# One SyncE issue moved ahead in the first step, and two weighting products moved from GpSimd to VectorE in the tail

## The diff under test

In step 0 SyncE issues `shift_rows(0, 1)` right behind `shift_rows(0, 0)`, ahead of `write_parts(1)`, `stack_k(1)` and `stack_q(1)`. In the tail VectorE weighs chunks 2 and 3 of group 6 (`weigh_late`), which GpSimd weighed before; `down` of these two chunks stands before `expert_in_T(7)`, and no longer behind `up(7, 0)` and `up(7, 1)`. Six of the filler transposes ahead of `expert_in_T` go, and two are added behind it.

```diff
             def step(f, a, p, q, abuf):
-                if at_start(a): shift_rows(a, 0, abuf)
+                if at_start(a):
+                    shift_rows(a, 0, abuf)
+                    shift_rows(a, 1, abuf)
                 if p is not None: write_parts(p, 1 - abuf)
                 if not at_start(a): shift_rows(a, 0, abuf)
                 if p is not None: stack_k(p, 1 - abuf)
-                shift_rows(a, 1, abuf)
+                if not at_start(a): shift_rows(a, 1, abuf)
                 if p is not None: stack_q(p, 1 - abuf)
...
+                    elif by_dve and 2 <= c < 2 + by_dve:
+                        pe.wait_ge(hv_sb, c - 1)
                     else:
-                        pe.wait_ge(hc_sb, SHARED * f + c + 1)
+                        pe.wait_ge(hc_sb, SHARED * f + c + 1 - by_dve)
...
             keep_clock(6, ps_st[1][:, 0:P])
             down(f - 1, (0, 1), 1 - last, f)
-            keep_clock(6, ps_st[1][:, 0:P])
+            down(f - 1, (2, 3), 1 - last, by_dve=2)
             expert_in_T(f)
-            keep_clock(3, ps_st[1][:, 0:P])
+            keep_clock(5, ps_st[1][:, 0:P])
             up(f, 0)
-            down(f - 1, (2,), 1 - last)
             router(f)
             up(f, 1)
-            down(f - 1, (3,), 1 - last)
             up(f, 2)
-            down(f - 1, (4,), 1 - last)
+            down(f - 1, (4,), 1 - last, by_dve=2)
...
+            def weigh_late(c):
+                dve.wait_ge(s_crep[0], 32 * (f - 1) + 32)
+                dve.wait_ge(hid_sb, NCH * (f - 1) + c + 1)
+                v.tensor_tensor(hid[:, 1 - last, c, :], hid[:, 1 - last, c, :], crep[:, c, :], ALU.mult).then_inc(hv_sb, 1)
+
             gate(f - 1, 8)
             hidden(f - 1, 8, 1 - last)
+            weigh_late(2)
+            weigh_late(3)
             x2_low(f)
...
-            for pair in range(1, PAIRS):
+            for pair in range(2, PAIRS):
                 weigh_experts(NG - 2, pair, (NG - 2) % 2)
```

More of the change, by code:

```diff
@@ L197, in xattn_moe_kernel @@
         seed0_sb, seed1_sb = sem("seed0_sb"), sem("seed1_sb")
-        nmr2_sb, minus_sb = sem("nmr2_sb"), sem("minus_sb")
+        nmr2_sb, minus_sb, hv_sb = sem("nmr2_sb"), sem("minus_sb"), sem("hv_sb")
         zero_sb, dve_pads, act_pads, pool_pads = (
@@ L529, in up, with down @@
                 last.then_inc(up_mm, 1)
-            def down(f, chunks, buf, out_product=None, weighted_sb=None):
+            def down(f, chunks, buf, out_product=None, weighted_sb=None, by_dve=0):
                 for c in chunks:
@@ L679, in _ @@
             down(f - 1, (0, 1), 1 - last, f)
-            keep_clock(6, ps_st[1][:, 0:P])
+            down(f - 1, (2, 3), 1 - last, by_dve=2)
             expert_in_T(f)
-            keep_clock(3, ps_st[1][:, 0:P])
+            keep_clock(5, ps_st[1][:, 0:P])
             up(f, 0)
-            down(f - 1, (2,), 1 - last)
             router(f)
             up(f, 1)
-            down(f - 1, (3,), 1 - last)
             up(f, 2)
-            down(f - 1, (4,), 1 - last)
+            down(f - 1, (4,), 1 - last, by_dve=2)
             up(f, 3)
-            down(f - 1, (5,), 1 - last)
+            down(f - 1, (5,), 1 - last, by_dve=2)
             up(f, 4)
-            down(f - 1, (6,), 1 - last)
+            down(f - 1, (6,), 1 - last, by_dve=2)
             weights_T_twice(f)
             up(f, 5)
-            down(f - 1, (7,), 1 - last)
+            down(f - 1, (7,), 1 - last, by_dve=2)
             pe.wait_ge(cwT_sb, f + 2)
```

## The computation

```python
x = x + attention(layernorm(x), ctx, ctx)       # softmax(Q K^T / sqrt(8) + bias[h]) V, then Wo
h = layernorm(x)
shared = silu(h @ Sg) * (h @ Su) @ Sd
cw = top-2 of softmax(h @ Wr), the rest zero
routed = sum over e of cw[:, e] * ((silu(h @ Wg[e]) * (h @ Wu[e])) @ Wd[e])
x = x + routed + shared
```

## Baseline

| | |
|---|---|
| time, median of 3 | 241.05 us |
| profiled execution | 241.2 us, span 239.4 us |
| busy: PE, DVE, ACT, POOL | 217.2, 174.7, 119.0, 75.4 us |
| chain that ended last | PE 46%, issue 29%, POOL 10%, DVE 5%, DMA 4% |
| granted clock | 0.9 or more in every fortieth of the span but the sixth (29.9 to 35.9 us), 0.5 there |
| 16 value products (L456) | 1.93 us from 32.33, 1.07 us from 38.32 |
| issue to landing, median | in_wd 4.9 us, x_all 3.3 us, stacks_sb<-qk_dram 3.3 us |
| wd, issued | at 32.35 us, once the Q stacks of group 1 have landed |
| ScalarE scales wd_sb (L821) | 43.10 to 44.25 us, the next x2n starts at 44.73 |

### Its profile

How to read it: one execution, slowest core, us unless ns; L and a number is a source line. 1 busy time by engine, 2 the same in 40 slices (tenths; PEclk the granted TensorE clock), 3 DMA queues, 4 the chain that set the end, 5 groups by cost and what they waited for, 6 DMA issues and landing times.

```text
span 239.4 us, 6083 instructions
## 1 busy us (share of the span) xinstructions
PE 217.2 (91%) x1942; PEld 177.2 (74%) x1942; DVE 174.7 (73%) x610; ACT 119.0 (50%) x283; POOL 75.4 (31%) x180
## 2 busy tenths in 40 slices
PE   2989387888999999999999999999999989989995
PEld 2667244676789788887888787887897779868985
DVE  4689504699579966996799678967896689654791
ACT  8475423647443654366336633574446434753420
POOL 2510002401193109410770068014900390029000
PEclk9999959999999999999999999999999999999999
DMA  5553566032704170144314340335032700160000
GB/s 155 164 93 103 133 162 233 4 100 51 175 1 104 52 181 17 57 95 124 77 43 103 92 107 4 96 96 149 3 101 58 191 0 4 50 154 1 1 25 22
DMA packets 13079, 20.24 MB, mean 85 GB/s; under 512 B 2800, under 2 KB 9440, under 8 KB 12544
## 3 DMA queue, kind: packets, MB, share of 16 engines
q1 hardware_dynamic: 12624, 18.77, 30.3%
q10 hardware_dynamic: 432, 1.19, 1.5%
HBM read 16.03 MB, written 3.78 MB: 83 GB/s over the span
## 4 chain that ended last, share of the span: by engine, by line
PE 46%; issue 29%; POOL 10%; DVE 5%; DMA 4%; ACT 3%; SPq 0%; DVEq 0%; POOLq 0%; ACTq 0%
PE ps_m L549 9%; PE ps_up L523 8%; POOL hid L1315 6%; PE ps_pv L456 5%; PE ps_st L437 4%; PE ps_up L528 4%; DVE nmax L975 3%; PE ps_pv L463 3%; PE ps_s L379 2%; DMA stacks_sb<-qk_dram 2%; PE ps_st L491 2%; PE ps_st L397 1%; DMA ident<-in_c_ident 1%; PE ps_m L478 1%; ACT probs L747 1%
## 5 line engine op out<-in xcount | busy, mean ns | idle before, releaser
L799 ACT ACTIVATE th<-ps_up 128x256 f32<-128x256 f32 x72 | 27.7, 384 | 39.0 <-PE ps_up L528 38.5
L747 ACT ACTIVATE probs<-ps_st 128x512 f32<-128x512 f32 x64 | 36.8, 592 | 16.9 <-PE ps_st L437 16.7
L549 PE MATMUL ps_m<-wd_sb,hid 128*128 128x128 f32 x288 | 44.8, 283 | 0.0
L975 DVE TENSOR_REDUCE nmax<-ps_s 128x4 f32<-128x512 f32 x64 | 42.0, 680 | 0.8 <-issue 0.4
L1079 DVE SCALAR_TENSOR_TENSOR tg<-th,ps_up 128x256 f32<-128x256 f32 x72 | 29.7, 413 | 13.3 <-ACT th L799 12.5
L1315 POOL TENSOR_TENSOR hid<-hid,crep 128x256 f32<-128x256 f32 x56 | 39.1, 729 | 0.2 <-issue 0.2
L549 PEld LDWEIGHTS ps_m<-wd_sb,hid 128*128 128x128 f32 x288 | 37.6, 191 | 1.0
L1085 DVE TENSOR_TENSOR hid<-tg,ps_up 128x256 f32<-128x256 f32 x72 | 29.7, 412 | 1.0
L523 PE MATMUL ps_up<-x_hi,wg_hi 128*128 128x256 f32 x72 | 26.6, 369 | 0.4 <-ACT x_hi L780 0.2
L437 PE MATMUL ps_st<-stacks_sb 98*128 98x128 f16 x256 | 25.6, 224 | 0.4 <-DMA stacks_sb<-nmT 0.3
L1279 POOL TENSOR_TENSOR ve<-mv,eps_sb 128x1 f32<-128x1 f32 x16 | 3.0, 191 | 71.5 <-DVE mv L1026 71.5
(11 more groups left out here) (147 smaller groups left out, 446.6 us busy)
## 6 DMA issues: line engine op xcount, KB each, us to landing
crep<-cw_dram SPq DMA_DIRECT2D x28, 256.0 KB, 4.6
stacks_sb<-qk_dram SPq DMA_DIRECT2D x32, 128.0 KB, 3.3
qk_dram<-qk_parts SPq DMA_DIRECT2D x16, 128.0 KB, 1.8
out_y<-x_all SPq DMA_DIRECT2D x8, 128.0 KB, 4.6
wg_sb<-in_wgT ACTq DMA_DIRECT2D x1, 576.0 KB, 3.5
wu_sb<-in_wuT ACTq DMA_DIRECT2D x1, 576.0 KB, 3.3
wd_sb<-in_wd SPq DMA_DIRECT2D x1, 576.0 KB, 4.9
x_all<-in_x SPq DMA_DIRECT2D x2, 256.0 KB, 3.3
```

What stands on the lines that cost most here:

```text
L549: last = mm(ps_dn[:, b * P:(b + 1) * P], hid[:, buf, c, b * P:(b + 1) * P], wd_sb[:, c, :], start=(c == 0 and b == 0), stop=(c == SHARED), ...
L747: fn(probs[:, b, g * HG * P:(g + 1) * HG * P], scores_bank(a, g)[:], ACT.Exp).then_inc(exp_sb, 1)
L799: fn(th[:, c % 2, :], ps_up[c % 2][:, 0, :], ACT.Tanh, scale=0.5).then_inc(tanh_sb, 1)
L975: v.tensor_reduce(nmax[:, b, HG * g:HG * g + HG], ps_s[g % 2][:].rearrange("p (h j) -> p h j", h=HG), AX_X, ALU.max, negate=True).then_inc ...
```

## Forecast, written ahead of the run

First step bound by TensorE's wait for late-issued shift rows, later steps by TensorE's own order of work, the tail not by TensorE. Sum: 241.05 - 5.3 + 0.1 = 235.9 us, range 234.8 to 237.6.

## On the chip

The edit saved 1.6% of the run time.

| | time, median | ratio to before |
|---|---|---|
| kernel before | 240.95 us (240.48 to 241.5, 4 runs) | |
| changed kernel | 237.3 us (236.51 to 237.65, 4 runs) | 0.9843, 95% interval 0.9808 to 0.9878 |

The change saves 3.65 us between the medians. The profiled execution took 236.51 us with a span of 234.7 us; it is the fastest of the four, at a mean granted clock of 1.0. The other three took 236.97, 237.65 and 237.63 us, at 0.993, 0.992 and 0.986. That difference turned out to matter.

A forecast was written before the change was run, and what follows sets the result against it.

The forecast's parts named there:

- The forecast for the first step: First step: 3.8 us from the earlier shift rows plus 2.0 us behind them, less 0.5 us lost, gives 5.3 us.
- The idle time: First step, TensorE's 4.48 us wait for the second sequence's shift rows: it goes on at 27.1, not 30.96, 3.8 us earlier.
- The first fall of the clock: First step, value products behind the idle stretch: the clock holds instead of 0.5, the stretch from 30.96 to 38.32 shrinks 2.0 us.
- What comes back: First step: group 1 transfers go out about 1 us later, wd lands at 38.1, ScalarE wants it at 37.2; 0.5 us lost.
- the way to the other side: Later group 1 reads and wd hold ScalarE and TensorE by about the gain, the clock falls there; ends at about 241.5 us.
- The clock after the change: First step, at the shift rows: with an idle time of 0.6 us the clock should hold.
- The way on: Later steps, limited by TensorE's own order of work, hand on the first step's 5.3 us.
- The tail: Tail, not limited by TensorE: router's earlier end gains about 0.15 us, transposes delayed about 0.2 us; 0.1 us counted as lost.

## Afterwards

### Why the prediction held, and where it was off

The main cause: SyncE issues its transfers in program order, and the second sequence's shift rows stood behind the wait and the transfers of group 1 although their source was ready. With the SyncE order changed alone the kernel took 236.03 us against 240.69 for the kernel before beside it, 4.66 us less; with the tail changed alone it took 240.82 us. The full change measured 237.3 against 240.95 us, 3.65 us less; 235.9 us had been predicted, with a range of 234.8 to 237.6. Below, `x_hi` is ScalarE's copy of the expert input, which marks each step, and filler transposes are transposes of a constant whose result nobody reads, put in to keep TensorE busy.

The forecast for the first step, 5.3 us, met 5.23 us at the first `x_hi`, and that is luck: more was gained than predicted (6.9 us and not 5.8) and more was lost again (1.7 us and not 0.5).

- The idle time. Predicted: the shift rows go out at about 24.95, TensorE goes on at 27.1 instead of 30.96. Right: it went on at 26.68, 4.3 us earlier and not 3.8, and the last 0.39 us of idle were ended by ScalarE. The landing is no longer what it waits for. Some 0.2 us of the 4.3 are a difference between the two executions ahead of the moved transfer.
- The first fall of the clock. Predicted: the 0.5 clock behind the idle stretch disappears and gives 2.0 us more. Right in kind: with the wait left in the kernel before and filled by 32 filler transposes, the stretch shrank from 7.36 to 4.76 us and the kernel took 238.84 us, 1.85 us less than before. The term was a bit small: from TensorE's going on to the second value products the changed kernel took 4.75 us against 7.36 before, 2.6 us less and not 2.0. The Trainium skill ("TensorE: Matmul & The Clock Gate", section "HAM oscillation — how this bites in real kernels") describes the same thing: TensorE waits for a DMA, is throttled, and its next burst starts at the low rate. The trace of the kernel before agrees: the granted clock was 1.00 from 24 to 30 us, most of it the pause of 4.48 us, and 0.54 and 0.50 in the next two stretches of 3 us.
- What comes back. Predicted: 0.5 us, at ScalarE's scaling of wd (the down weights), which waits for its load. This step failed. ScalarE did not wait for wd, because another load came first: x for groups 2 and 3, issued at 29.39 behind the later group 1 transfers. (wd was issued at 33.69 and not at 33.2, and landed at 37.7 and not at 38.1.) VectorE waited 3.71 us for it, with the first attention residual and the second attention tile behind it in its order of work; TensorE paused 2.14 us. Of the 6.9 us, 5.4 were left at the next attention transpose and 5.2 at the first `x_hi`. With that load issued early the transpose came 1.33 us sooner, which shows the cause. But the K reads and wd were then issued 1.8 and 1.7 us later, ScalarE waited 2.74 us for wd, the clock fell in the first experts' step, and the kernel took 238.99 us. That is the way to the other side that the prediction named, a new wait for wd with the clock falling in it; in the changed kernel itself the wait was for x.
- The clock after the change. Predicted: with an idle time of 0.6 us at the shift rows it should hold. It held there, but the sum had no term for a fall elsewhere, and this step failed too. The mean granted clock was 0.986 to 0.993 in seven of the eight runs of the changed kernel and 1.0 in one. The one trace with a fall has it behind the new pause for x (1.00, then 0.64 and 0.79 in the next stretches of 3 us). With 16 filler transposes in the pause all four runs stood at 1.0 and the kernel took 236.35 us, against 237.41 for the changed kernel on the same chip: 1.06 us. Not all of this is shown to be the clock's. From the attention transpose to the first `x_hi` the low clock cost 0.61 us (5.10 against 4.49). Another 0.74 us of the distance between the two traces lies some 60 us later, at full clock, where one SyncE issue took 1.22 us and not 0.46 and TensorE waited 0.73 us for shift rows.
- The way on. Predicted: later steps hand the gain on. With SyncE's order changed alone they did (5.24 us at the first `x_hi`, 5.26 at the last). In the profiled execution of the full change they did not: 0.44 us went between the second and the third `x_hi`, where a VectorE conversion took 0.80 us and not 0.17 beside GpSimd's products.
- The tail. Predicted: 0.1 us lost, since the up products wait for VectorE's hidden products and not for TensorE. Right in the sum: no change with the tail alone (ratio 1.0004, 0.9981 to 1.0027). Taking 0.9 us of down products out made the tail behind the transposes 0.24 us shorter (0.15 had been counted), and the way to them became 0.22 us longer. The prediction had this delay (0.2 us) at the down products ahead of the transposes. Nearly all of it came another way: GpSimd's multiply ahead of x2n (the normalized expert input) took 0.40 us and not 0.19 beside VectorE's weighting. The Trainium skill ("GPSIMD Engine Reference", section "1. Specifications") states that GpSimd's SBUF interfaces are shared with VectorE and contended by its instructions with two SBUF inputs; `weigh_late` is one, and the trace agrees.

The mechanism of the gain was right, two steps of what follows it were not, and the forecast was 1.4 us too low. The two profiled executions are 4.69 us apart and the medians 3.65 us, as the other three first runs of the changed kernel, with clocks below 1.0, took 0.46 to 1.14 us more than the profiled one. One thing stays open: with SyncE's order alone the same pause of 2.1 us was there, and the clock stayed at 1.0 in all four runs, while of the eight runs of the full change only one stood at 1.0. The two programs are alike up to the tail. Chance, a shift of some tenths of a microsecond in the start, or the chip may decide this; no run tells them apart.

### What to carry to other kernels

When a wait is taken out, list every load that the following stretch needs and compare its landing with the new, earlier time of its first reader; a load with slack before may be the next wait. Count a TensorE pause twice, once for its length and once for the low clock that may follow it: here filling the wait with idle work gave 1.85 us behind a pause of 4.5 us and 1.06 us behind one of 2 us, of which the trace puts 0.61 us on the low clock itself. Work taken from TensorE gains nothing where its products start as soon as another engine frees their buffer.

### What had not been expected of the hardware

A pause as short as 1.84 us in TensorE's own row (in the second profile of the changed kernel, with TensorE busy for 1.16 of 3 us around it) was followed by a granted clock of 0.64 and 0.79 in the next two stretches of 3 us, yet a pause of 2.14 us in the first profile of the same kernel, with TensorE busy for 0.88 of 3 us, was followed by 1.00. So in these runs neither the length of the pause nor the work around it tells what the clock does. A load of 256 KB put ahead of three DRAM writes (64 to 128 KB) moved the reads that depend on them by 1.8 us: the writes went out 0.6 us later and took 2.8 us to land instead of 1.8. And a VectorE conversion of 128x16 elements took 0.17 us in one execution and 0.80 us in another of the same step, beside GpSimd's products.
